# Two-layer decoder on one core: maxima in three bf16 parts, normalisation on GpSimd, projections ahead of AV

### What does this kernel compute?

```
x = x + linear_attention(norm(x))
x = x + softmax_attention(norm(x), ctx)            # first segment
x = x + ternary_ffn(norm(x))
x = x + softmax_attention(norm(x))                 # second segment, keys and values from x itself
x = x + softmax_attention(norm(x), ctx, mask)      # third segment
x = x + routed_experts(norm(x))                    # one of 8 experts for each token

def softmax_attention(x, c):
    q, k, v = split_heads(x @ Wq + bq), split_heads(c @ Wk + bk), split_heads(c @ Wv + bv)
    p = softmax(q @ k.T / sqrt(8))                 # masked scores are -1e30 in the third
    return merge_heads(p @ v) @ Wo + bo
```

### What does the change do?

- The row maxima, four columns for each of four head groups, are split on VectorE: the upper 16 bits are one bf16 part, what is left goes to a second and a third part by two small subtractions. The constant that subtracts the maxima gets ones for all three parts, and that product reads both operands as bf16 (the upper half of each fp32 word).
- The normalisation moves from VectorE at the start of the iteration to GpSimd at the end of the one before.
- TensorE makes K, Q and V, in this order, between the score visit and AV; before, AV came first, and then V, K, Q.
- VectorE takes the layer norm statistics ahead of the reciprocal, no longer behind it.
- ScalarE evicts Q ahead of the copy of the transposed tiles, so V comes last.

```diff
-            c[p % QUARTER == NPQ * b + g, C_SEL + ...] = -1.0
+            for part in range(3):
+                c[p % QUARTER == 2 * NPQ * part + NPQ * b + g, C_SEL + ...] = -1.0
...
+        def upper(parts):
+            return parts[:, :, :].bitcast(BF16).rearrange("p j (c two) -> p j c two", two=2)[:, :, :, 1]
+        def upper_of(rows):
+            return rows.bitcast(BF16).rearrange("p (c two) -> p c two", two=2)[:, :, 1]
...  VectorE
-                    if live(t + 6):
-                        wait(dve, s["t_done"], t + 5)
-                        layernorm_scale(nc, dve, k, tile_of(t + 6, seg), ln, xn[r % 2][:, :], ready_at=t + 7
-                                        ).then_inc(ln["normed"], 1)
                     if live(t + 3):
...
                         largest(1)
+                        dve.wait_ge(s["max_done"], 2 * t + 8)
+                        nc.vector.tensor_tensor(mx[:, :, 4:8], mx[:, :, 0:4], upper(mx)[:, :, 0:4], ALU.subtract).then_inc(s["max_mid"], 1)
+                        dve.wait_ge(s["max_mid"], t + 4)
+                        nc.vector.tensor_tensor(mx[:, :, 8:12], mx[:, :, 4:8], upper(mx)[:, :, 4:8], ALU.subtract).then_inc(s["max_low"], 1)
...
-                    if live(t + 1):
-                        dve.wait_ge(s["av_done"], t + 2)
-                        nc.vector.reciprocal(rden[:, :], ps_o[:, P:2 * P]).then_inc(s["rden"], 1)
                     if live(t + LEAD):
...
                         nc.vector.bn_stats(ln["st"][:, :], ...).then_inc(ln["stats"], 1)
+                    if live(t + 1):
+                        dve.wait_ge(s["av_done"], t + 2)
+                        nc.vector.reciprocal(rden[:, :], ps_o[:, P:2 * P]).then_inc(s["rden"], 1)
...
                     if live(t + LEAD):
+                        wait(dve, ln["normed"], t + LEAD)
                         layernorm_var(nc, ln)
...  GpSimd
                         pool.wait_ge(ln["var"], t + LEAD + 1)
+                        wait(pool, ln["normed"], t + LEAD)
...
                         nc.gpsimd.tensor_tensor(ln["r"][:, :], ln["ve"][:, :], ln["half"][:, :], ALU.pow).then_inc(ln["rstd"], 1)
+                        wait(pool, s["t_done"], t + 6)
+                        layernorm_scale(nc, pool, k, tile_of(t + LEAD, seg), ln, xn[(r + 1) % 2][:, :], ready_at=t + LEAD + 1
+                                        ).then_inc(ln["normed"], 1)
...  ScalarE: the two evictions of Q move ahead of the copy into xcts
...  TensorE
-                                    ps_s[:, j, 256 + P * b:256 + P * b + P], k.const[rows, C_SEL + P * b:C_SEL + P * b + P],
-                                    xcts[(r + 1) % 2][rows, MT:MT + P], start=False, stop=b == 1)
+                                    ps_s[:, j, 256 + P * b:256 + P * b + P], upper_of(k.const[rows, C_SEL + P * b:C_SEL + P * b + P]),
+                                    upper_of(xcts[(r + 1) % 2][rows, MT:MT + P]), start=False, stop=b == 1)
...  the block of AV and sums moves behind the projections, whose order becomes K, Q, V
...
-                        pe.wait_ge(s["max_done"], 2 * t + 8)
+                        pe.wait_ge(s["max_low"], t + 4)
                         nc.tensor.transpose(ps_m[:, MT:MT + P], mx[:, :, :].rearrange("p j c -> p (j c)"), ident
                                             ).then_inc(s["mt_done"], 1)
```

More of the change, by code:

```diff
@@ L68, in constants @@
         for g in range(NPQ):
-            c[p % QUARTER == NPQ * b + g, C_SEL + P * b + S * g:C_SEL + P * b + S * g + S] = -1.0
+            for part in range(3):
+                c[p % QUARTER == 2 * NPQ * part + NPQ * b + g, C_SEL + P * b + S * g:C_SEL + P * b + S * g + S] = -1.0
     for g in range(NPQ):
@@ L410, in layernorm_rstd, with layernorm_scale @@
     nc.gpsimd.tensor_tensor(ln["r"][:, :], ln["ve"][:, :], ln["half"][:, :], ALU.pow).then_inc(ln["rstd"], 1)
-def layernorm_scale(nc, dve, k, n, ln, out, ready_at):
-    dve.wait_ge(ln["rstd"], ready_at)
-    return nc.vector.tensor_scalar(out, k.x[:, col(n), :].rearrange("p a d -> p (a d)"), ln["mv"][:, 0:1],
+def layernorm_scale(nc, pool, k, n, ln, out, ready_at):
+    pool.wait_ge(ln["rstd"], ready_at)
+    return nc.gpsimd.tensor_scalar(out, k.x[:, col(n), :].rearrange("p a d -> p (a d)"), ln["mv"][:, 0:1],
                                    ln["r"][:, 0:1], ALU.subtract, ALU.mult)
@@ L675, in softmax_attention @@
         names = ["consts", "product", "t_done", "mt_done", "xct_sb", "proj_done", "q_sb", "k_sb", "km_done", "v_sb",
-                 "visit_done", "max_done", "exp_done", "av_done", "rden", "norm_done", "y_done", "biased", "x_done"] + [
+                 "visit_done", "max_done", "max_mid", "max_low", "exp_done", "av_done", "rden", "norm_done", "y_done", "biased", "x_done"] + [
                  "rstats", "rmv", "rve", "rpow", "rprod", "rshift", "rtail", "rxn", "rt_done", "l_done", "lg_sb", "order",
@@ L1012, in body @@
                         nc.scalar.activation(rk[:, :], ps_r, ACT.Copy).then_inc(s["rk_sb"], 1)
+                    if live(t + 5):
+                        q_in = ps_j[:, 0:P].rearrange("p (b q) -> p b q", b=2)
+                        for h2 in range(2):
+                            nc.scalar.activation(qm[(r + 1) % RING][:, :, h2, :], q_in, ACT.Identity,
+                                                 bias=qb[:, number(t + 5, seg), h2:h2 + 1],
+                                                 scale=qmask[:, h2:h2 + 1]).then_inc(s["q_sb"], 1)
                     lo, hi = 4 * P, 0
@@ L1025, in body @@
                     if live(t + 5):
[L1026 to L1030, removed]
                         for g2 in range(NPQ):
@@ L1161, in body @@
                         wait(pe, s["v_sb"], 2 * t + 10)
+                        nc.tensor.matmul(ps_j[:, P:2 * P], w[:, 1, :], xct[:, kv:kv + P], start=True, stop=True)
+                        nc.tensor.matmul(ps_j[:, 0:P], w[:, 0, :], xct[:, XN:XN + P], start=True, stop=True)
                         for b in range(2):
@@ L1165, in body @@
                                 first = kv + S * b + QUARTER * (c % 2)
-                                nc.tensor.matmul(
+                                last = nc.tensor.matmul(
                                     ps_j[rows, 2 * P + S * b:2 * P + S * b + S].rearrange("p (j d) -> p j d", j=4),
@@ L1169, in body @@
                                     w[:, 2, :].rearrange("p (j g d) -> p j g d", j=4, g=NPQ)[:, :, c // 2, :], start=True, stop=True)
-                        nc.tensor.matmul(ps_j[:, P:2 * P], w[:, 1, :], xct[:, kv:kv + P], start=True, stop=True)
-                        nc.tensor.matmul(ps_j[:, 0:P], w[:, 0, :], xct[:, XN:XN + P], start=True, stop=True
-                                         ).then_inc(s["proj_done"], 1)
+                        last.then_inc(s["proj_done"], 1)
+                    if live(t + 1):
+                        pe.wait_ge(s["exp_done"], 2 * t + 4)
+                        pe.wait_ge(s["v_sb"], 2 * t + 4)
+                        wait(pe, s["norm_done"], t + 1)
+                        p_in, v_in = pt[(r + 1) % 2], vz[(r + 1) % RING]
+                        for b in range(2):
+                            for h2 in range(2):
+                                for j in range(4):
+                                    nc.tensor.matmul(ps_o[QUARTER * j:QUARTER * j + QUARTER, S * b:S * b + S],
+                                                     v_in[:, 4 * b + j, QROWS * h2:QROWS * h2 + QROWS], p_in[:, j, b, h2, :],
+                                                     start=h2 == 0, stop=h2 == 1)
+                        for h2 in range(2):
+                            for j in range(4):
+                                last = nc.tensor.matmul(
+                                    ps_o[QUARTER * j:QUARTER * j + QUARTER, P:2 * P].rearrange("p (b q) -> p b q", b=2),
+                                    k.const[:, C_OZ + QROWS * h2:C_OZ + QROWS * h2 + QROWS], p_in[:, j, :, h2, :],
+                                    start=h2 == 0, stop=h2 == 1)
+                        last.then_inc(s["av_done"], 1)
                     if live(t + 3) or live(t + 6) or routed(t - 2, seg):
```

### Where does the old version spend its time?

The page is one execution under the profiler, slowest core; times in us unless marked ns, Lnnn a source line. Parts: engine busy times, 40 slices in busy tenths (PEclk is TensorE's granted clock), DMA queues, the critical chain, the costliest instruction groups (busy, mean ns, idle before and its releaser), DMA issues. The chain is left out here.

```text
span 1602.5 us, 74456 instructions
## 1 busy us (share of the span) xinstructions
PE 1453.2 (91%) x27803; PEld 1189.0 (74%) x27804; DVE 1107.4 (69%) x3445; ACT 1028.6 (64%) x2819; POOL 756.0 (47%) x2066
## 2 busy tenths in 40 slices
PE   6999599999989999999999998888898987499997
PEld 4777388888864444458888887777777776499997
DVE  5888567777768888867777776667777776344443
ACT  6998277777757877876776776666666665133332
POOL 3553144444433443434444443557777776444443
PEclk9999599999999999999999999999999999699999
DMA  7992000000000000000000000111111111377674
GB/s 200 396 398 102 9 18 21 20 19 21 21 6 1 0 0 0 0 1 4 4 4 4 4 4 21 26 28 35 38 39 36 38 38 28 122 228 229 227 229 145
DMA packets 85366, 110.87 MB, mean 69 GB/s; under 512 B 33682, under 2 KB 62501, under 8 KB 85102
## 3 DMA queue, kind: packets, MB, share of 16 engines
q1 hardware_dynamic: 80494, 98.01, 19.1%
q0 software_dynamic: 4320, 8.53, 1.5%
q10 hardware_dynamic: 288, 0.50, 0.1%
HBM read 63.34 MB, written 44.12 MB: 67 GB/s over the span
## 5 line engine op out<-in xcount | busy, mean ns | idle before, releaser
L983 ACT ACTIVATE sx_pt<-sx_ps_s 128x512 f32<-128x512 f32 x384 | 228.6, 597 | 169.3 <-DVE sx_mx L800 107.5
L944 POOL TENSOR_TENSOR sx_km<-sx_kt,const_sb 128x128 f32<-128x128 f32 x384 | 145.8, 399 | 393.7 <-ACT sx_kt L1009 285.4
L800 DVE TENSOR_REDUCE sx_mx<-sx_ps_s 128x8 f32<-128x512 f32 x384 | 247.2, 684 | 15.4 <-PE sx_ps_s L1116 10.0
L415 DVE TENSOR_SCALAR sx_xn<-x_sb,sx_ln_mv,sx_ln_r 128x128 f32<-128x128 f32 x192 | 66.7, 347 | 217.2 <-POOL sx_ln_r L967 217.1
L822 DVE RECIPROCAL sx_rden<-sx_ps_o 128x128 f32<-128x128 f32 x192 | 180.8, 942 | 6.0 <-PE sx_ps_o L1135 6.0
L1376 PE MATMUL sx_ps_s<-w1t,ffn_xdt 128*128 128x512 f32 x384 | 175.5, 592 | 0.0
L1028 ACT ACTIVATE sx_qm<-sx_ps_j,sx_qb,const_sb 128x128 f32<-128x128 f32 x384 | 153.7, 455 | 0.0
L1099 PE MATMUL sx_ps_s<-sx_km,sx_qm 32*128 32x128 f32 x3072 | 141.3, 298 | 0.1
L1024 ACT ACTIVATE sx_xct<-sx_ps_m 128x256 f32<-128x256 f32 (+3 forms) x203 | 96.0, 473 | 57.9 <-PE sx_ps_m L1188 40.3
L1130 PE MATMUL sx_ps_o<-sx_pt,sx_vz 128*32 128x64 f32 x6144 | 126.0, 223 | 0.6 <-DVE sx_ot L836 0.6
L1135 PE MATMUL sx_ps_o<-sx_pt,const_sb 128*32 128x128 f32 x3072 | 121.8, 273 | 2.8 <-issue 2.8
(11 more groups left out here) (249 smaller groups left out, 3709.0 us busy)
## 6 DMA issues: line engine op xcount, KB each, us to landing
exp_w1b<-in_L_ffn_w_dram SPq DMA_DIRECT2D x71, 512.0 KB, 3.7
x_sorted<-no_row SPq DMA_DIRECT2D x1, 34320.0 KB, 94.9
sx_cn<-in_ctx_dram SPq DMA_DIRECT2D x128, 64.0 KB, 2.0
exp_xg<-x_sorted SPq DMA_DIRECT2D x71, 66.0 KB, 2.5
sx_mi<-in_mask_BxSxS_ik_dram SPq DMA_DIRECT2D x128, 32.0 KB
out_dram<-exp_y,exp_token POOLq DMA_INDIRECT x71
x_sorted<-x_sb,place POOLq DMA_INDIRECT x64, 2.4
x_sb<-in_x_dram SPq DMA_DIRECT2D x1, 512.0 KB, 5.0
```

The source lines that it names most:

```text
L800: nc.vector.tensor_reduce(mx[:, 2 * hf:2 * hf + 2, 0:4], ps_s[:, 2 * hf:2 * hf + 2, 0:256].rearrange("p j (c x) -> p j c x", x=S), axis=AX ...
L944: last = nc.gpsimd.tensor_tensor(km[(r + 1) % RING][:, b, :, :], kt[:, b, :].unsqueeze(1).broadcast_to([P, NPQ, S]), kmask.unsqueeze(2).br ...
L983: nc.scalar.activation(pt[r % 2][:, 2 * hf:2 * hf + 2, :, :, :].rearrange("p j b h q -> p j (b h q)"), ps_s[:, 2 * hf:2 * hf + 2, 256:512] ...
```

### How long did it take before?

| | |
|---|---|
| median of 3 runs | 1599.52 us (1598.76 to 1601.2) |
| profiled execution: its own time / span | 1604.31 / 1602.5 us |
| PE / PEld busy | 1453.2 us (91%) / 1189.0 us (74%) |
| DVE busy | 1107.4 us (69%) |
| ACT busy | 1028.6 us (64%) |
| POOL busy | 756.0 us (47%) |
| granted TensorE clock, mean | 0.972 |

### Did it help?

New time over old: 0.9736, so faster.

The changed kernel takes 1556.11 us (median; 1554.7 to 1559.2) beside 1599.14 us for the kernel before in the same comparison: ratio 0.9736, 95% interval 0.9713 to 0.9759. The forecast was 1568 us, range 1543 to 1602.

The account below looks back on a forecast made before the run. The prediction took two close limits to bound the kernel: a loop through the maxima, held by VectorE's late normalisation, and an otherwise full TensorE. It summed 1599.5 - 38 + 6 = 1568 us, range 1543 to 1602.

Parts of the forecast that it names:

- the loop closes through the maxima and their transposition: Self-attention stage: VectorE's late normalisation delays the reductions, which release the transposition; TensorE's loads had stood idle 0.28 us for it.
- 0.3 us a tile in the first two stages: First two stages: idle 0.28 us and 0.25 us of shorter product, taken as 0.3 us per tile, 38 us off.
- the third stage loses 0.1 us a tile, 6 us: Third stage: later AV delays the reciprocal 0.3 to 0.4 us, shorter visit returns 0.25 us; net 6 us on.
- The way to a slower kernel: Reciprocal waits for later AV in every stage, VectorE's chain becomes the loop: 1638 us; slower had chance 0.20.

### Why was the prediction right, and where its steps were off?

The forecast was a faster kernel at 1568 us, from 38 us off the first two attention stages and 6 us on in the third; it took 1556.11 us, ratio 0.9736. Direction and main place were right.

**Main cause.** In the kernel before a loop of VectorE and GpSimd set the pace: reductions, reciprocal, statistics, GpSimd's root, and the normalisation that stood in front of the next reductions. In the second stage, the self-attention, it took 3.98 and 4.15 us a tile in turn, 4.07 us on average, a little above the 3.88 us of TensorE's own work. Taking the normalisation out of it, on GpSimd and an iteration ahead, opens the loop: alone it took the kernel to 1574.27 us, ratio 0.9833, and TensorE then ran at 3.88 us a tile with no wait for the maxima. Only on a full TensorE does the bf16 product pay. With the other changes in place it took the second stage from 4.03 to 3.70 us a tile and the kernel from 1604.63 to 1556.11 us; in the kernel before, alone, it made the time 1650.49 us beside 1601.39 us. With the normalisation merely put behind the reductions, still on VectorE, the second stage's median fell to 3.97 us and the time to 1593.51 us, so its place is part of the gain; what the rest comes from was not separated.

**The parts do not add.** With the bf16 parts alone the kernel was 3% slower, since the two subtractions lengthened the loop that bound it. The normalisation and the new order together, with the maxima in fp32, took 1604.63 us and gained nothing. Normalisation and bf16 parts without the new order took 1572.16 us. All three took 1556.11 us.

**The step "the loop closes through the maxima and their transposition".** Half right. The late normalisation was named, but the loop was put through the visit on TensorE. Shortening the visit alone, by the bf16 parts, made the second stage's period longer (4.40 us), and between two reductions in that run all 4.40 us lie on VectorE and GpSimd. The two limits did lie close together. The prices on VectorE were right: the reductions, said to start 0.6 us earlier, came 0.65 us earlier behind the visit (0.70 to 0.05 us), and the two subtractions, put at 0.4 us, cost 0.42 us.

**The step "0.3 us a tile in the first two stages".** It added 0.28 us for which TensorE's loads had stood idle and 0.25 us of shorter product, and cut the sum to 0.3 us because the reciprocal behind the later AV would leave VectorE little room. The mean interval fell by 0.25 us in the first stage and 0.41 us in the second, together 41.4 us of spans instead of 38. That the sum came out near was luck. The loads stood idle only in every second tile (21 times from 770 to 940 us), and opening the loop gave 0.19 us in the second stage (4.07 to 3.88). The product gave 0.33 us (4.03 to 3.70), not 0.25. What took some of it back was not VectorE: the new order costs TensorE itself 0.15 us, since with the same fp32 products, and full in both, it needs 4.03 us a tile in the new order and 3.88 us in the old. So 0.19 - 0.15 + 0.33 makes the 0.37 us from 4.07 to 3.70. The rows place 0.12 of the 0.15 us where AV's sums, 32 columns wide, are followed by a transposition over 128. The Trainium skill, page "TensorEngine Tiling (Array Packing)", section "Key Properties", says that changing the tiling mode drains TensorE; the 0.20 us in which the loads stood there without a releaser agree with that, though no run measured the change of shape by itself.

**The step "the third stage loses 0.1 us a tile, 6 us".** This term was not met: the stage became 2.5 us shorter, next to nothing. The step let the later AV hold the reciprocal, and with it the mask, by 0.3 to 0.4 us, against a visit 0.25 us shorter. With the maxima in fp32 the new order does more than that: VectorE waits for AV in 57 of 60 tiles, the reciprocal starts 1.89 us behind the reductions instead of 1.33 us (medians), and the stage takes 369.8 us where it took 349.9 us in the old order. In the changed kernel the two subtractions and the statistics fill that time, and the reciprocal starts 1.93 us behind the reductions. What the step left out is that the reductions themselves, rid of the normalisation, start 0.41 us sooner behind the visit. So the mask comes only 0.17 us later, and the visit returned 0.33 us.

**The way to a slower kernel.** It had the reciprocal wait for the later AV until VectorE's chain became the loop. In the second stage of the changed kernel VectorE waits for the visit ahead of the reductions (0.18 us in the tile shown) and for AV only twice from 760 to 940 us, so that chain is close, but not the limit.

### What carries over to other kernels?

Follow the period of a loop from one start of an operation to its next before costing a change: here TensorE showed 91% busy, and yet a chain of VectorE and GpSimd, on average 0.19 us a tile longer than TensorE's work, set the pace. When two limits lie that close, a change to one engine pays only after the other limit has been moved, and the same edit can cost 3% before and give 3% afterwards, so parts are to be judged together. An operation that only feeds a later iteration should not stand in front of the work that closes this one.

### What did the runs show of the hardware?

- The same normalisation of a 128x128 fp32 tile takes 347 ns on VectorE and 800 ns on GpSimd, 2.3 times as long; off the loop, the kernel became faster even so (1574.27 us with that move alone).
- A subtraction of 128x16 elements on VectorE shows 0.17 us; the two, with a semaphore each, moved the operation behind them from 1.20 to 1.62 us after the start of the reductions, 0.42 us (kernel before, without and with the bf16 parts alone).
- Eight bf16 products over 32 rows and 128 columns last 0.29 us, where the fp32 ones, as 16 instructions, last 0.62 us, although each bf16 operand is read from every other 16-bit word.
